# VectorE's consumers later, masks eight slots ahead, attention divided after the product, row scaling split between engines

**Profile.** The page is one execution under the profiler, slowest core; times in us unless marked ns, Lnnn a source line. Parts: engine busy times, 40 slices in busy tenths (PEclk is TensorE's granted clock), DMA queues, the critical chain, the costliest instruction groups (busy, mean ns, idle before and its releaser), DMA issues. The chain is left out here.

```text
span 6213.3 us, 118414 instructions
## 1 busy us (share of the span) xinstructions
PE 5358.3 (86%) x27576; PEld 3205.2 (52%) x27576; DVE 5190.4 (84%) x23505; ACT 3078.1 (50%) x9121; POOL 3437.2 (55%) x3205
## 2 busy tenths in 40 slices
PE   5648998898898988988899889898898889988978
PEld 3434555555555555555555555555555555555547
DVE  4569898898988888889889888898888988988960
ACT  2324555555555555555555455555555555555540
POOL 0006666566566665666656656666566665665630
PEclk7559999999999999999999999999999999999985
DMA  3025555555555555556555555555555655555534
GB/s 82 16 59 144 148 145 143 141 148 145 153 149 144 146 141 142 147 141 153 141 138 150 139 150 147 145 147 139 142 145 145 156 140 136 148 141 151 147 102 143
DMA packets 465143, 851.33 MB, mean 137 GB/s; under 512 B 146349, under 2 KB 339825, under 8 KB 450225
## 3 DMA queue, kind: packets, MB, share of 16 engines
q1 hardware_dynamic: 363057, 635.60, 38.0%
q0 software_dynamic: 101376, 207.82, 13.6%
HBM read 726.37 MB, written 79.00 MB: 130 GB/s over the span
## 5 line engine op out<-in xcount | busy, mean ns | idle before, releaser
L793 POOL DMA_INDIRECT rows<-tabg,row_of x3168 | 3424.3, 1081 | 2516.2 <-issue 1387.9
L903 PE MATMUL bank<-wt,tbl 128*128 128x384 f32 x7044 | 2924.1, 498 | 0.0
L1056 ACT ACTIVATE wt<-bank 128x384 f32<-128x384 f32 x3520 | 1711.9, 490 | 1975.5 <-PE bank L931 1924.0
L903 PEld LDWEIGHTS bank<-wt,tbl 128*128 128x128 f32 x7044 | 1270.8, 195 | 248.6 <-issue 23.1
L931 PE MATMUL bank<-drop,out 128*128 128x384 f16 x3520 | 1174.0, 334 | 95.3 <-DVE drop L1245 95.3
L927 PE MATMUL bank<-pairs,sel_score 128*128 128x384 f16 x3520 | 1183.6, 336 | 26.2 <-issue 16.5
L1245 DVE TENSOR_TENSOR drop<-rep 128x1536 f16<-128x1536 f16 x881 | 835.7, 949 | 32.8 <-PE bank L931 16.9
L1230 DVE SCALAR_TENSOR_TENSOR part<-rows,share,part 128x128 f32<-128x128 f32 x2376 | 677.7, 347 | 44.6
L931 PEld LDWEIGHTS bank<-drop,out 128*128 128x128 f16 x3520 | 353.0, 100 | 550.1 <-issue 397.4
L927 PEld LDWEIGHTS bank<-pairs,sel_score 128*128 128x128 f16 x3520 | 358.3, 102 | 422.7 <-issue 143.0
L878 PE MATMUL bank<-ident,probn 66*66 66x66 f32 x1611 | 177.5, 247 | 385.0 <-ACT probn L1016 380.6
(11 more groups left out here) (180 smaller groups left out, 6934.6 us busy)
## 6 DMA issues: line engine op xcount, KB each, us to landing
tbl<-in_table SPq DMA_DIRECT2D x448, 512.0 KB
rep<-rk_d SPq DMA_DIRECT2D x444, 384.0 KB
rows<-tabg,row_of POOLq DMA_INDIRECT x3168
pairs<-split SPq DMA_DIRECT2D x888, 48.0 KB
rep<-rk_d SPq DMA_DIRECT2D x444, 48.0 KB
kv_d<-kv_s SPq DMA_DIRECT2D x111, 192.0 KB, 2.1
kT<-kv_d SPq DMA_DIRECT2D x180, 99.0 KB
vT<-kv_d SPq DMA_DIRECT2D x180, 99.0 KB
```

Source lines behind the costliest of these rows:

```text
L793: pool.indirect_dma_start(rows[t][:, r, :], None, tabg[x], bass.IndirectOffsetOnAxis(ap=row_of[x][:, t, r:r + 1], axis=0)).then_inc(d_rows ...
L903: last = nc.tensor.matmul(kv_b[p][:, 0:BLK], tbl[p][:, c, :], wt[c % 4][:], start=(c == 0), stop=(c == CHUNKS - 1))
L1056: nc.scalar.activation(wt[c % 4][:], score_b[c % 3][:, 0:BLK], ACT.Exp).then_inc(s["probs"], 1)
```

**Old kernel.**

| | us |
|---|---|
| time, median of 2 runs (6233.2 to 6268.21) | 6250.7 |
| profiled execution, its own time | 6215.01 |
| its span in the profile | 6213.3 |
| TensorE matmul busy | 5358.3 (86%) |
| TensorE weight load busy, beside it | 3205.2 (52%) |
| VectorE busy | 5190.4 (84%) |
| ScalarE busy | 3078.1 (50%) |
| GpSimd busy | 3437.2 (55%) |

**Computes.**

```python
def _pk(x, Wq_pk, pk_keys):                     # 16 of 64*64 keys for each token and head
    q = (x @ Wq_pk).reshape(b, n, P, HEADS, DIM_KEY).transpose(2, 0, 1, 3, 4)
    sim = jnp.einsum('pbnhd,pkhd->pbnhk', q, pk_keys)
    scores, idx = jax.lax.top_k(sim, PK_TOPK)   # 16 rows, 16 columns
    score = scores[0][..., :, None] + scores[1][..., None, :]
    final_scores, pk_idx = jax.lax.top_k(score.reshape(...), FINAL_TOPK)
    return jax.nn.softmax(final_scores, axis=-1), final_indices

q = (x @ Wq).reshape(b, n, HEADS, DIM) * DIM ** (-0.5)
k = jnp.einsum('bnhk,bnhkd->bnhd', kv_scores, keys_table[ind])
v = jnp.einsum('bnhk,bnhkd->bnhd', kv_scores, values_table[ind])
sim = jnp.where(causal, jnp.einsum('bihd,bjhd->bhij', q, k), neg)
attn = jax.nn.softmax(sim, axis=-1)
out = jnp.einsum('bhij,bjhd->bhid', attn, v)
return out.transpose(0, 2, 1, 3).reshape(b, n, HEADS * DIM) @ Wo
```

**Modification.** The steps of the attention and of the selection stand at other slots on each engine; the lead-in before the loop has 57 slots instead of 52; masks are made two groups ahead. The exponentials of the attention are no longer summed and scaled: the value operand gets 64 columns of ones, the product gives the sums in 64 further partitions, ScalarE makes their inverse as exp(-ln), and VectorE multiplies. Of the 16 gathered rows of a token ScalarE scales the first four, VectorE adds the other twelve to them, and TensorE adds four partial sums where it added two.

```diff
-LEAD = 52
-WEIGH = (14, 30, 46, 62, 78, 94, 114, 130, 146)
+LEAD = 57
+WEIGH = (6, 23, 39, 54, 71, 86, 108, 123, 136)
...
-        part = sb("part", [128, 4, 2 * C])
-        half_rows = [sb(f"half_rows{t}", [128, 2, 2 * C]) for t in range(TILES)]
+        part = [sb(f"part{t}", [128, 4, 2 * C]) for t in range(TILES)]
...
-        v_s = sb("v_s", [HALF, 2 * NB, C])
+        v_s = sb("v_s", [HALF, 2 * NB, 2 * C])
...
 # TensorE. select: the ranks' turn at sub 3 (was 0), the scores' turn at sub 5 (was 2)
 # attend: v transposes at sub 4 (was 2), second half of the scores at sub 6 (was 5)
                 if sub in (15, 16):
                     half = sub - 15
-                    hold(pe, s["att_p"], n + 1, passed["pe"])
+                    hold(pe, s["att_exp"], n * NB + (2, 3)[half], passed["pe"])
...
-                                                       probn[:, b * 198 + k * HALF:b * 198 + (k + 1) * HALF], ident[0:HALF, 0:HALF])
+                                                       prob[:, b * 198 + k * HALF:b * 198 + (k + 1) * HALF], ident[0:HALF, 0:HALF])
...
-                        nc.tensor.matmul(Ck[0:C, b * T:(b + 1) * T], v_s[:, 2 * b, :], pT[:, b * 198:b * 198 + T], start=True, stop=False)
+                        nc.tensor.matmul(Ck[:, b * T:(b + 1) * T], v_s[:, 2 * b, :], pT[:, b * 198:b * 198 + T], start=True, stop=False)
...
-                for y in range(2):
-                    last = nc.tensor.matmul(Gb, half_rows[t][:, y, :], ident[:], start=(y == 0), stop=(y == 1))
+                for y in range(4):
+                    last = nc.tensor.matmul(Gb, part[t][:, y, :], ident[:], start=(y == 0), stop=(y == 3))
...
-                        if slot - 7 in WEIGH:
+                        if slot - 8 in WEIGH:
...
 # ScalarE. select: top_exp at sub 14 (was 10), ln_total 16 (12), sc_hi 1 of the next phase (18),
 # ranks 4 (1), split 6 and 7 (3 and 4), cell_exp 11 (7)
-                if sub == 3:
+                if sub == 5:
                     act.wait_ge(s["v_ps"], n + 1)
...
-                if sub in (9, 10, 11):
-                    b = sub - 9
+                if sub in (11, 12, 13):
+                    b = sub - 11
...
-                                                    bias=negmax[:, b, a:a + 1], accum_out=psum_[:, 2 * b + a:2 * b + a + 1])
-                    if b == NB - 1:
-                        last.then_inc(s["att_exp"], 1)
-                if sub == 13:
-                    act.wait_ge(s["att_rec"], n + 1)
-                    for k in range(2 * NB):
-                        lo, wide = (k // 2) * 198 + (k % 2) * HALF, (HALF, T)[k % 2]
-                        last = nc.scalar.activation(probn[:, lo:lo + wide], prob[:, lo:lo + wide], ACT.Copy, scale=prec[:, k:k + 1])
-                    last.then_inc(s["att_p"], 1)
+                                                    bias=negmax[:, b, a:a + 1])
+                    last.then_inc(s["att_exp"], 1)
...
                 if sub == 19:
                     act.wait_ge(s["pv"], n + 1)
-                    act.wait_ge(d_o, i * (32 * HEADS) + 16 * (m + 1))
-                    nc.scalar.activation(oT[:], Ck[0:C, 0:ATT], ACT.Copy).then_inc(s["o_sb"], 1)
+                    nc.scalar.activation(ln_sums[:], Ck[C:2 * C, 0:ATT], ACT.Ln).then_inc(s["ln_sums"], 1)
+                    act.wait_ge(s["ln_sums"], n + 1)
+                    nc.scalar.activation(inv_sums[:], ln_sums[:], ACT.Exp, scale=-1.0).then_inc(s["inv_sums"], 1)
+
+            def scale_rows(i, g, t, half):
+                if half == 0:
+                    act.wait_ge(d_rows[t], i * (512 * NG) + 256 * (g + 1))
+                    act.wait_ge(s["turned_rows"], i * (6 * NG) + (3 * g + t + 1))
+                for y in (2 * half, 2 * half + 1):
+                    last = nc.scalar.activation(part[t][:, y, :], rows[t][:, y, :], ACT.Copy, scale=share[g % NG][:, t, y:y + 1])
+                if half == 1:
+                    last.then_inc(s["scaled"], 1)
...
+                        for y in range(2):
+                            if slot - 1 - y in WEIGH:
+                                w = WEIGH.index(slot - 1 - y)
+                                scale_rows(i, q * NG + w // 3, w % 3, y)
...
 # VectorE
                 if half == 0:
-                    dve.drain()
-                    dve.wait_ge(d_rows[t], i * (512 * NG) + 256 * (g + 1))
-                for r in range(8 * half, 8 * half + 8, 4):
-                    if r:
+                    dve.wait_ge(s["scaled"], i * (6 * NG) + (3 * g + t + 1))
+                for r in ((4,), (8, 12))[half]:
+                    if r > 4:
                         dve.drain()
...
                 if half == 1:
-                    dve.drain()
-                    dve.wait_ge(s["turned_rows"], i * (6 * NG) + (3 * g + t + 1))
-                    nc.vector.tensor_tensor(half_rows[t][:], part[:, 0:2, :], part[:, 2:4, :], ALU.add).then_inc(s["weighed"], 1)
+                    last.then_inc(s["weighed"], 1)
...
 # attend: the two reduces into negmax at sub 4 and 6 (were 5 and 7)
-                if sub == 12:
-                    dve.wait_ge(s["att_exp"], n + 1)
-                    nc.vector.reciprocal(prec[:], psum_[:]).then_inc(s["att_rec"], 1)
+                if sub == 16:
+                    dve.wait_ge(s["inv_sums"], n + 1)
+                    dve.wait_ge(d_o, i * (32 * HEADS) + 16 * (m + 1))
+                    nc.vector.tensor_tensor(oT[:], Ck[0:C, 0:ATT], inv_sums[:], ALU.mult).then_inc(s["o_sb"], 1)
...
                         if c % GROUP == 0:
-                            if c + GROUP < CHUNKS:
-                                mask(i, e, c // GROUP + 1)
-                            else:
-                                mask(i, e + 1, 0)
+                            mask(i, e + (c // GROUP + 2) // GROUPS, (c // GROUP + 2) % GROUPS)
```

More of the change, by code:

```diff
@@ L562, in main @@
         qT = sb("qT", [C, ATT])
-        v_s = sb("v_s", [HALF, 2 * NB, C])
+        v_s = sb("v_s", [HALF, 2 * NB, 2 * C])
+        ln_sums = sb("ln_sums", [C, ATT])
+        inv_sums = sb("inv_sums", [C, ATT])
         prob = sb("prob", [HALF, NB * 198])
-        probn = sb("probn", [HALF, NB * 198])
         negmax = sb("negmax", [HALF, NB, 3])
-        psum_ = sb("psum_", [HALF, 2 * NB])
-        prec = sb("prec", [HALF, 2 * NB])
         pT = sb("pT", [HALF, NB * 198])
@@ L579, in main @@
                  "hi", "lo", "turned", "split_sb", "rank", "ranks_ps", "ranks_sb",
-                 "far", "cell_exp", "rows_known", "weighed", "turned_rows", "kvg_sb",
-                 "q_ps", "q_sb", "v_ps", "v_sb", "negmax", "att_exp", "att_rec", "att_p", "pt0", "pt0_sb",
+                 "far", "cell_exp", "rows_known", "scaled", "weighed", "turned_rows", "kvg_sb",
+                 "q_ps", "q_sb", "v_ps", "v_sb", "negmax", "att_exp", "ln_sums", "inv_sums", "pt0", "pt0_sb",
                  "pt1", "pt1_sb", "pv", "o_sb"]
@@ L640, in turned_rows @@
         def turned_rows(q, slot):
-            return q * 3 * NG + sum(w + 7 < slot for w in WEIGH)
+            return q * 3 * NG + sum(w + 8 < slot for w in WEIGH)
         @block.sync
@@ L729, in select @@
                     e = before(b, k)[0] * ND + x
-                    if sub == 2:
+                    if sub == 5:
                         spread_ranks(i, e)
-                    if sub == 5:
+                    if sub == 8:
                         move_pairs(i, e)
@@ L763, in _ @@
                         for x in range(NG):
-                            if slot == WEIGH[3 * x + 2] + 10:
+                            if slot == WEIGH[3 * x + 2] + 11:
                                 store_kvg(i, q, x)
@@ L825, in select @@
                 tail = kind == "d" and not first(i, b * HEADS + k)
-                if sub == 14 or sub in (0, 2) and tail:
+                if sub == 14 or sub in (3, 5) and tail:
                     bank_free(i, q, slot)
-                if sub == 0 and tail:
+                if sub == 3 and tail:
                     pe.wait_ge(s["rank"], dense(i, e, 1))
@@ L833, in select @@
                     last.then_inc(s["ranks_ps"], 1)
-                if sub == 2 and tail:
+                if sub == 5 and tail:
                     pe.wait_ge(s["lo"], dense(i, e, 1))
@@ L855, in attend @@
                     nc.tensor.matmul(Bk[0:C, 0:ATT], wqs[:, head(kind, x), :], ya[:], start=True, stop=True).then_inc(s["q_ps"], 1)
-                if sub == 2:
+                if sub == 4:
                     hold(pe, s["o_sb"], n + 1, passed["pe"])
@@ L860, in attend @@
                     last.then_inc(s["v_ps"], 1)
-                if sub in (3, 5):
-                    half = (3, 5).index(sub)
+                if sub in (3, 6):
+                    half = (3, 6).index(sub)
                     hold(pe, (s["q_sb"], s["v_sb"])[half], n + 1, passed["pe"])
@@ L884, in attend @@
                     for b in range(NB):
```

(78 more changed lines are left out.)

**Outcome.** The kernel now needs 4.4% less time.

The kernel after takes 5974.6 us (two runs, 5973.4 to 5975.8) against 6250.7 us (6233.2 to 6268.2): ratio 0.956, interval 0.944 to 0.967. Its profiled execution took 5973.4 us with a span of 5971.7 us; that of before had 6213.3 us.

The account below looks back on a forecast made before the run. It took TensorE to become the loop's bound, closely followed by VectorE: floor 3,710 plus 130 us of waits, 3,840 per 4,000, 4% less. So 6,250 - 220 + 8, about 6,040 us, between 5,900 and 6,190.

Parts of the forecast that it names:

- The time: Whole kernel: 6,040 us, between 5,900 and 6,190, with chance 0.74 for faster by over 2%.
- the sum: Whole kernel: 6,250 us, less 220 over the loop's 5,500 us, plus 8 for five more slots ahead of the loop.
- VectorE's net saving of 160 us in 4,000: VectorE in the loop: loses first scaling and halving add, gains 127 divisions (70 us); net about 160 us less per 4,000.
- In the steady loop two engines share the bound.: Steady loop before the change: TensorE busy 541 and VectorE 537 of 600 us, so both bound it.
- The gain taken from TensorE's waits: TensorE in the loop: its 263.9 us wait for probabilities and 63.7 us for masks per 4,000 were to be relieved.
- TensorE becomes the bound, closely followed by VectorE: Loop after the change: TensorE's floor near 3,710 us per 4,000 against VectorE's near 3,650.
- TensorE's added passes: TensorE in the loop: as many matmul passes again as it has for half_rows, 101.7 us more per 4,000.
- 130 us of remaining waits: Loop after the change: 130 us of waits kept for uneven slots, giving 3,840 us per 4,000.
- the floor: TensorE in the loop: 4,000 us less its idle tenth plus the 101.7 us of added passes, near 3,710.
- ScalarE loses more than it gains: ScalarE in the loop: its work was to shrink on balance, and it is half idle; no size given.
- The way to the other side: VectorE's slot 16 and scaled rows: new waits fully replace old, TensorE's 101.7 us comes on top, 6,390 us; slower given 0.06.

**Why the prediction was near in time and wrong in its weights.**

The change has three parts: the row split (ScalarE scales four of the 16 gathered rows of a token, and TensorE adds four partial sums where it added two), the late division (the attention is divided by its sums after the product with the values), and the timetable (steps at other slots, a longer lead-in, masks eight slots ahead).

The main cause of the measured 4.4% is that the row split takes work off VectorE. VectorE's need for one slot (4,000 us less its waits on others, by the number of slots) fell from 1.501 to 1.431 us, and the slot from 1.573 to 1.504 us. With the row split alone the kernel took 6041.0 us, 0.968 of the time before. With only the row split undone it took 6374.1 us, slower than before (1.022). And added work of 0.049 us a slot that nothing waits for, put on VectorE in the kernel after, lengthened the slot by 0.042 us and the time to 6129.7 us. The late division on top of the split gives the rest: the two together, without the timetable, took 5969.2 us (0.956).

- **The time.** 6,040 us was forecast and 5974.6 us measured, within the range. The profiled spans fell by 242 us where the sum had 212 us. Of the measured 276 us the other 34 us lie in the starting point: the sum started from the median of 6,250 us, while the profiled execution, from which every row came, had taken 6215.0 us.
- **VectorE's net saving of 160 us in 4,000.** This held. It is 0.063 us a slot, and the need fell by 0.070 us. The multiply lasted 559 ns where 0.55 us was reckoned.
- **"In the steady loop two engines share the bound."** This was read from busy times, 541 and 537 of 600 us, and it is the first step that failed. By need for a slot the two were not level before: VectorE's was 1.501 us, TensorE's 1.422. The forecast had both numbers, about 3,800 of 4,000 us for VectorE and nine tenths of them for TensorE, but it read TensorE's waits as a cost of the chain and the timetable, and not of VectorE's load.
- **The gain taken from TensorE's waits, because the chain before the probabilities goes, VectorE gets room and the masks come eight slots ahead.** This step failed with it. The late division alone removes the 263.9 us wait of TensorE for the normalised probabilities, and the kernel got slower, 6334.0 us (1.016): the wait came back as 275.7 us for masks. In the kernel before, ScalarE had stood 269.0 us for VectorE's reciprocal in that chain, and VectorE only 16.5 us for the exponentials: the wait was for a late VectorE. The timetable alone gave 6351.4 us (1.018), and all of the change without it gave 5969.2 us (0.956), the same as with it. In the other pairs the new timetable was slower: 0.983 against 0.968 with the split alone, 1.022 against 1.016 with the late division alone. So no run here shows a gain from it; where the attention was divided early, its steps had to be fitted to the new slots, and another fit might do better.
- **The late division has worth only beside the split.** With VectorE relieved, the old chain costs time of its own: with the split alone the need fell by 0.091 us but the slot by 0.052 us only, and the slot stands 0.111 us above VectorE's need; with the late division beside it, 0.081 us (old slots). That is worth 1.2% with the old slots (0.968 to 0.956) and 2.8% with the new ones (0.983 to 0.956).
- **"TensorE becomes the bound, closely followed by VectorE".** The runs do not bear this out. TensorE's need by the same reckoning is 1.439 us after and VectorE's 1.431, so they are level on paper; but about 85% of the work added to VectorE was paid for, with TensorE's work unchanged. In that kernel TensorE's need rose as well, to 1.465 us, while its mean granted clock fell from 0.98 to 0.97: a need is no fixed cost of an engine's work. A TensorE with less or more work and all else equal was not tried, so its own share stays open.
- **TensorE's added passes.** 101.7 us in 4,000 was reckoned for the two more products of each turned sum. All products of this kind together grew from 0.040 us a slot (101.7 / 2,543) to 0.068 us (180.7 / 2,659), which is 71 us for the old number of slots, so the term was 43% too large. TensorE's busy time a slot grew less still, from 1.412 to 1.429 us. Its mean granted clock rose from 0.96 to 0.98 and the product of the table with the exponentials fell from 498 to 491 ns in the mean. The four kernels without the row split, whose TensorE waited 0.145 to 0.165 us a slot, had means of 0.94 to 0.96; the five with it, at 0.065 to 0.097 us, 0.97 or 0.98. The Trainium skill (TensorE: Matmul & The Clock Gate, What's actually happening) names two levels, 1.2 and 2.4 GHz; read with it, these means (0.94 to 0.98 of full speed) are stretches spent mostly at 2.4 GHz, and no row here speaks against that.
- **130 us of remaining waits.** TensorE's waits on other engines came to 174 us in 4,000 (80.6 for ranks, 62.3 for sums, 27.5 for ScalarE's copy, and small ones), and 25 us of issue beside them. For the old number of slots the waits and issue are 190 us, 60 more than the 130 kept. TensorE's busy time there is 3,634 us where the floor had 3,710, which is 76 too many. Two errors of opposite sign nearly cancelled, and that the total came out close is luck to that extent.
- **"ScalarE loses more than it gains".** It did not: its busy time a slot went from 0.830 to 0.833 us. ScalarE is busy 55% of the time after, and the sum had no term that rests on this.
- **The way to the other side: the new waits of VectorE replace the old ones in full, 6,390 us.** The new waits of VectorE on ScalarE are real (115.9 us at the multiply), but its waits in sum hardly moved, 182.4 to 196.0 us in 4,000; they took the place of its waits for attention scores instead of adding to them.

**What to carry to other kernels.**

Where two engines are each about nine tenths busy and tied in both directions, reckon each one's need for a unit of work (the stretch less its waits on others, by the units) before reading the list of waits; the longest wait names a place, not always a cause: follow it back through the engines between, as one line (ScalarE 269.0 us for VectorE) did here; taking it away can move it elsewhere at a loss. Take work off the engine with the greatest need first, and move it to one with spare time (here ScalarE at half load). A longer chain or a tighter order is worth mending only after that, and added idle work on the suspected engine tests the suspicion cheaply.

**What the runs showed of the hardware.**

A short VectorE instruction cost its queue less than its duration. The added 128x48 adds lasted 200 ns in the mean, and each lengthened VectorE's need by 0.098 us (0.049 us a slot, one in two slots). At 3003.07 us the next instruction starts 0.10 us after the add began; within the same 12 us of the trace other adds have 0.10 to 0.37 us there. How much of an add fell into time in which VectorE would have stood in a drain anyway was not taken apart. The Trainium skill (VectorE: DVE Perf Modes, The DRAIN you can't avoid) says that the next operation waits for the pipe to empty, and that one which is not held starts earlier; the 0.10 us is the second case. An estimate from mean durations would have put the cost at double.

More waiting went with a lower clock of TensorE. In the kernel with only the row split undone the mean granted clock was 0.94 against 0.98, and TensorE's need was 1.468 us a slot against 1.439, though it had two products fewer for each turned sum.
